# The last sums of a mixture-of-experts layer in PSUM, with ten chunks, and a tile loop that begins eight tiles earlier

### Which function is being tuned?

```python
scores = xt @ gate_w + gate_b
topv, topi = jax.lax.top_k(scores, 2)
gates = jax.nn.softmax(topv, axis=-1)
cw = zeros((t, 24)).at[arange(t)[:, None], topi].add(gates)
for e in range(24):
    h = gelu(xt @ w1[e] + b1[e])          # 128 -> 512
    y = h @ w2[e] + b2[e]                 # 512 -> 128
    out = out + cw[:, e:e+1] * y
return x + out
```

### What does the change do?

The final sums: there are ten chunks of 2, 4, 4, 4, 4, 4, 4, 4, 1 and 1 rows of tokens. For the first eight, TensorE multiplies x by the identity into eight PSUM banks, which starts when the last tile's result has been taken, and adds to each bank the weighed second result in the same way when ScalarE has made it. VectorE then multiplies the first result by its gate and adds the bank, straight into `x_all`. The last two chunks are done by VectorE alone, with two multiply-adds each. GpSimd has no part in the sums.

The loop: 24 tiles are written out instead of 32, and seven turns run in the loop instead of six. The waits that SyncE and ScalarE had at tile 24 (`n == EARLY`) now stand in front of the loop (`late`), still ahead of their work for tile 24. TensorE's wait stays in the step of tile 23.

```diff
--- before.py
+++ after.py
@@ -50,7 +50,11 @@
 TILES = (TOPK * T + NE * (P - 1)) // P
 UNROLL, SLOTS = 8, 8
 TILES = -(-TILES // UNROLL) * UNROLL
-CHUNK = 4
+CHUNKS = (2, 4, 4, 4, 4, 4, 4, 4, 1, 1)
+FIRST = tuple(sum(CHUNKS[:c]) for c in range(len(CHUNKS)))
+NC = len(CHUNKS)
+ON_PE = NC - 2
+assert sum(CHUNKS) == NT and ON_PE == 8
 PADR = 16
 EARLY = 24
 FIRST_LOADS, AHEAD = 2, 4
@@ -252,6 +256,8 @@
         pv_bank = pv[:, :, :].rearrange("p r s -> p (r s)")
         lead_banks = [pa, *(bank[:, :, :].rearrange("p t s -> p (t s)") for bank in s2)]
         next_banks = [*(bank[:, :, :].rearrange("p t s -> p (t s)") for bank in s1), pa]
+
+        sum_banks = [pv[:, :, :].rearrange("p r s -> p (r s)"), pa, pm, pb, *lead_banks[1:], *next_banks[:2]]
 
         def own_columns(i, first, n):
 
@@ -300,10 +306,10 @@
         tile_out = [sem(f"tile_out{i}") for i in range(SLOTS)]
         tT_full, tT_done, ridx_done, w1_done = sem("tT_full"), sem("tT_done"), sem("ridx_done"), sem("w1_done")
         h_full, gelu_done, y_full, y_done = sem("h_full"), sem("gelu_done"), sem("y_full"), sem("y_done")
-        back = [sem(f"back{i}") for i in range(NT // CHUNK)]
+        back = [sem(f"back{i}") for i in range(NC)]
+        both_full, first_st = sem("both_full"), sem("first_st")
         inv_all = sem("inv_all")
         weighed, summed, stored = sem("weighed"), sem("summed"), sem("stored")
-        final = [sem(f"final{i}") for i in range(2)]
 
         def wait(eng, s, value):
 
@@ -335,11 +341,13 @@
             for b in range(NB - 4, NB):
                 step(b, b % 2)
 
-        def tile_pipeline(eng, step):
-
-            turns, early = TILES // UNROLL, EARLY // UNROLL + 1
-            for n in range(early * UNROLL):
+        def tile_pipeline(eng, step, late=None):
+
+            turns, early = TILES // UNROLL, EARLY // UNROLL
+            for n in range(EARLY):
                 step(n // UNROLL, n % UNROLL)
+            if late:
+                late()
             with eng.Fori(early, turns - 1) as turn:
                 for k in range(UNROLL):
                     step(turn, k)
@@ -352,8 +360,16 @@
 
         def chunk(c):
 
-            n = CHUNK * TOPK * D
-            return w1[:, :, :].rearrange("p e f -> p (e f)")[:, c * n:(c + 1) * n].rearrange("p (t k d) -> p t k d", t=CHUNK, k=TOPK)
+            first, n = FIRST[c] * TOPK * D, CHUNKS[c] * TOPK * D
+            return w1[:, :, :].rearrange("p e f -> p (e f)")[:, first:first + n].rearrange("p (t k d) -> p t k d", t=CHUNKS[c], k=TOPK)
+
+        def chunk_rows(c):
+
+            return slice(FIRST[c], FIRST[c] + CHUNKS[c])
+
+        def in_bank(c, i, n):
+
+            return sum_banks[c][:, i * D:(i + n) * D]
 
         class Tile:
 
@@ -584,11 +600,12 @@
 
                 if n == 6:
                     load_last(NB - 1)
-                elif n == EARLY:
-                    sp.wait_ge(table_done, 2)
-                    for i in range(2):
-                        sp.wait_ge(sent[i], QT * TOPK * 16 * NB // 2)
-                    sp.wait_ge(pads_out, 32)
+            def late_tiles():
+
+                sp.wait_ge(table_done, 2)
+                for i in range(2):
+                    sp.wait_ge(sent[i], QT * TOPK * 16 * NB // 2)
+                sp.wait_ge(pads_out, 32)
 
             def step(turn, k):
                 t = Tile(turn, k, 0)
@@ -599,19 +616,19 @@
                 if not isinstance(t.n, int) or t.n >= AHEAD:
                     load_tile(t)
 
-            tile_pipeline(sp, step)
+            tile_pipeline(sp, step, late_tiles)
 
             for u in range(SLOTS):
                 sp.wait_ge(tile_out[u], 16 * (TILES // SLOTS))
             sp.wait_ge(w1_done, TILES)
             rv = results.rearrange("(t p k) d -> p t (k d)", p=P, k=TOPK)
-            for c in range(NT // CHUNK):
-                sp.dma_start(chunk(c).rearrange("p t k d -> p t (k d)"), rv[:, c * CHUNK:(c + 1) * CHUNK, :]).then_inc(back[c], 16)
+            for c in range(NC):
+                sp.dma_start(chunk(c).rearrange("p t k d -> p t (k d)"), rv[:, chunk_rows(c), :]).then_inc(back[c], 16)
             ov = out.rearrange("p (t d) -> p t d", t=NT)
-            for c in range(NT // CHUNK):
-                sp.wait_ge(final[c % 2], c // 2 + 1)
-                sp.dma_start(ov[:, c * CHUNK:(c + 1) * CHUNK, :], x_all[:, c * CHUNK:(c + 1) * CHUNK, :]).then_inc(stored, 16)
-            sp.wait_ge(stored, 16 * (NT // CHUNK))
+            for c in range(NC):
+                sp.wait_ge(summed, c + 1)
+                sp.dma_start(ov[:, chunk_rows(c), :], x_all[:, chunk_rows(c), :]).then_inc(stored, 16)
+            sp.wait_ge(stored, 16 * NC)
 
 
         @block.tensor
@@ -929,6 +946,16 @@
             tile_pipeline(pe, tile_step)
 
 
+            pe.wait_ge(y_done, TILES)
+            for c in range(ON_PE):
+                nc.tensor.matmul(in_bank(c, 0, CHUNKS[c]), ident, x_all[:, chunk_rows(c), :].rearrange("p t d -> p (t d)"),
+                                 start=True, stop=False, skip_group_check=True)
+            for c in range(ON_PE):
+                pe.wait_ge(weighed, c + 1)
+                nc.tensor.matmul(in_bank(c, 0, CHUNKS[c]), ident, chunk(c)[:, :, 1, :],
+                                 start=False, stop=True, skip_group_check=True).then_inc(both_full, 1)
+
+
         @block.scalar
         def _(act):
             def exponents(b, h):
@@ -1078,8 +1105,9 @@
                     normalise_rows(last, s, 1)
                 elif n == 9:
                     take_x2T(last, pv_bank)
-                elif n == EARLY:
-                    act.wait_ge(table_done, 2)
+            def late_tiles():
+
+                act.wait_ge(table_done, 2)
 
             def tile_step(turn, k):
                 t = Tile(turn, k, 0)
@@ -1094,15 +1122,15 @@
                                                 ACT.Gelu, bias=wts[:, bass.ds(e * FC + (W_B1 + c), 1)])
                 last.then_inc(gelu_done, 1)
 
-            tile_pipeline(act, tile_step)
+            tile_pipeline(act, tile_step, late_tiles)
 
             act.wait_ge(gate_st, 1)
             nc.scalar.activation(gtmp[:, 1, :], gtmp[:, 0, :], ACT.Exp).then_inc(gexp_done, 1)
             act.wait_ge(gate_st, 4)
-            for c in range(NT // CHUNK):
+            for c in range(ON_PE):
                 act.wait_ge(back[c], 16)
-                for i in range(CHUNK):
-                    t = c * CHUNK + i
+                for i in range(CHUNKS[c]):
+                    t = FIRST[c] + i
                     y = chunk(c)[:, i, 1, :]
                     last = nc.scalar.activation(y, y, ACT.Copy, scale=gates[:, t, 1:2])
                 last.then_inc(weighed, 1)
@@ -1599,19 +1627,23 @@
             dve.wait_ge(gate_st, 3)
             nc.vector.tensor_tensor(gates[:, :, 1], gtmp[:, 1, :], gates[:, :, 0], ALU.mult).then_inc(gate_st, 1)
             dve.wait_ge(gate_st, 4)
-            for c in range(NT // CHUNK):
+            for c in range(ON_PE):
                 dve.wait_ge(back[c], 16)
-                dve.wait_ge(weighed, c + 1)
+                dve.wait_ge(both_full, c + 1)
                 y = chunk(c)
-                for i in range(CHUNK):
-                    t = c * CHUNK + i
-                    last = nc.vector.scalar_tensor_tensor(y[:, i, 0, :], y[:, i, 0, :], gates[:, t, 0:1], y[:, i, 1, :],
+                for i in range(CHUNKS[c]):
+                    t = FIRST[c] + i
+                    last = nc.vector.scalar_tensor_tensor(x_all[:, t, :], y[:, i, 0, :], gates[:, t, 0:1], in_bank(c, i, 1),
                                                           ALU.mult, ALU.add)
                 last.then_inc(summed, 1)
-                if c % 2 == 1:
-                    dve.wait_ge(summed, c + 1)
-                    xs = x_all[:, c * CHUNK:(c + 1) * CHUNK, :]
-                    nc.vector.tensor_tensor(xs, xs, y[:, :, 0, :], ALU.add).then_inc(final[1], 1)
+            for c in range(ON_PE, NC):
+                dve.wait_ge(back[c], 16)
+                y, t = chunk(c), FIRST[c]
+                nc.vector.scalar_tensor_tensor(x_all[:, t, :], y[:, 0, 0, :], gates[:, t, 0:1], x_all[:, t, :],
+                                               ALU.mult, ALU.add).then_inc(first_st, 1)
+                dve.wait_ge(first_st, c + 1 - ON_PE)
+                nc.vector.scalar_tensor_tensor(x_all[:, t, :], y[:, 0, 1, :], gates[:, t, 1:2], x_all[:, t, :],
+                                               ALU.mult, ALU.add).then_inc(summed, 1)
 
 
         @block.gpsimd
@@ -1822,10 +1854,6 @@
                                              oob_is_err=False).then_inc(tile_out[t.slot], 16)
 
             tile_pipeline(pool, tile_step)
-            for c in range(0, NT // CHUNK, 2):
-                pool.wait_ge(summed, c + 1)
-                xs = x_all[:, c * CHUNK:(c + 1) * CHUNK, :]
-                nc.gpsimd.tensor_tensor(xs, xs, chunk(c)[:, :, 0, :], ALU.add).then_inc(final[0], 1)
 
 
 def kernel(**inputs):
```

### Where does the old version spend its time?

The page is one execution under the profiler, slowest core; times in us unless marked ns, Lnnn a source line. Parts: engine busy times, 40 slices in busy tenths (PEclk is TensorE's granted clock), DMA queues, the critical chain, the costliest instruction groups (busy, mean ns, idle before and its releaser), DMA issues.

```text
span 593.6 us, 16730 instructions
## 1 busy us (share of the span) xinstructions
PE 512.5 (86%) x4402; PEld 386.0 (65%) x4403; DVE 393.1 (66%) x1179; ACT 343.3 (58%) x881; POOL 345.9 (58%) x623
## 2 busy tenths in 40 slices
PE   7699889899899999999999887868799999999900
PEld 5566455566556655665566557867799998999800
DVE  7698678679778887887687725545455545555446
ACT  2157566677677677767665654433355545555642
POOL 6556564777667766776675454456445554555521
PEclk9999889999999999999999998898799999999965
DMA  6455455545544554455444483122332222221074
GB/s 227 143 152 159 149 153 164 150 137 154 163 127 139 150 172 138 137 168 160 132 140 137 132 260 108 51 64 74 142 77 67 61 55 56 61 62 46 1 243 181
DMA packets 66130, 75.53 MB, mean 127 GB/s; under 512 B 11874, under 2 KB 52459, under 8 KB 65696
## 3 DMA queue, kind: packets, MB, share of 16 engines
q1 hardware_dynamic: 59840, 62.13, 36.1%
q0 software_dynamic: 5152, 10.70, 5.2%
q10 hardware_dynamic: 1088, 2.10, 1.2%
HBM read 50.99 MB, written 25.08 MB: 128 GB/s over the span
## 4 chain that ended last, share of the span: by engine, by line
PE 56%; issue 9%; DVE 8%; DMA 8%; SPq 6%; POOL 5%; ACT 2%; another core or an unknown queue 2%; ACTq 1%; POOLq 0%; DVEq 0%
PE s L899 13%; PE s L907 12%; PE pv L656 7%; PE s L625 6%; PE s L644 5%; DVE mx L1118 3%; SPq L435 2%; DMA w<-mrow 2%; PE pb L681 2%; DVE w L1608 2%; PE pb L697 2%; PE pb L682 1%; DMA w<-parts_out 1%; DMA parts_out<-qkp 1%
## 5 line engine op out<-in xcount | busy, mean ns | idle before, releaser
L1118 DVE TENSOR_REDUCE mx<-s 128x2 f32<-128x512 f32 x256 | 172.6, 684 | 66.9 <-PE s L625 64.4
L938 ACT ACTIVATE pr<-s 128x512 f32<-128x512 f32 x256 | 146.4, 589 | 82.1 <-PE s L644 76.5
L1093 ACT ACTIVATE pr<-s,wts 128x128 f32<-128x128 f32 x352 | 100.7, 369 | 93.8 <-PE s L899 72.5
L1820 POOL DMA_INDIRECT results<-pr,ridx x88 | 94.0, 1068 | 87.6 <-DVE pr L1289 55.3
L644 PE MATMUL s<-w 75*128 75x256 bf16 x512 | 99.3, 275 | 9.7 <-DMA w<-mrow 5.2
L625 PE MATMUL s<-w 72*128 72x256 bf16 x512 | 99.8, 276 | 7.6 <-DVE mx L1118 4.1
L907 PE MATMUL s<-w,pr 128*128 x704 | 96.8, 282 | 10.3 <-ACT pr L1093 5.4
L907 PEld LDWEIGHTS s<-w,pr 128*128 128x128 f32 x704 | 88.7, 198 | 11.6 <-issue 11.6
L1702 POOL DMA_INDIRECT dispatched<-pay,pos x64 | 63.9, 998 | 31.6 <-issue 11.1
L625 PEld LDWEIGHTS s<-w 72*128 72x128 bf16 x512 | 40.7, 100 | 49.8 <-DVE mx L1118 29.6
L656 PE MATMUL pv<-pr,vm 128*32 128x256 f32 x1024 | 71.5, 398 | 0.5 <-ACT pr L938 0.5
(11 more groups left out here) (209 smaller groups left out, 814.8 us busy)
## 6 DMA issues: line engine op xcount, KB each, us to landing
w<-in_w SPq DMA_DIRECT2D x20, 512.0 KB, 4.0
w<-parts_out SPq DMA_DIRECT2D x32, 288.0 KB
w<-parts_out SPq DMA_DIRECT2D x96, 96.0 KB
parts_out<-qkp SPq DMA_DIRECT2D x16, 384.0 KB
tin<-dispatched SPq DMA_DIRECT2D x88, 66.0 KB
weighed_out<-weighed_sb SPq DMA_DIRECT2D x16, 256.0 KB
w<-results SPq DMA_DIRECT2D x8, 512.0 KB, 7.6
outT<-weighed_out SPq DMA_DIRECT2D x16, 128.0 KB
```

The lines of the kernel that those rows point to most:

```text
L938: nc.scalar.activation(pr[h // NG % 2][:, h % NG, :, :], s2[h % 2][:, :, :], ACT.Exp, scale=SCALE).then_inc(exp_done, 1)
L1093: last = nc.scalar.activation(hT[t.pair][:, c, :], hps[t.pair][:, :, :].rearrange("p a s -> p (a s)")[:, c * P:(c + 1) * P], ACT.Gelu, bia ...
L1118: nc.vector.tensor_reduce(mx[j % 2][:, :, g], s1[h % 2][:, :, :], AX.X, ALU.max).then_inc(max_done, 1)
L1820: nc.gpsimd.indirect_dma_start(results, bass.IndirectOffsetOnAxis(ap=ridx[t.slot][:, 0:1], axis=0), yo[t.slot], None, bounds_check=TOPK * ...
```

### How long did it take before?

| | us |
|---|---|
| median of three runs | 598.53 |
| lowest, highest | 596.14, 602.67 |
| the profiled execution | 595.82 |
| its span, first to last instruction | 593.6 |

### Did it help?

The edit saved 1.0% of the run time.

| | before | after |
|---|---|---|
| median of 20 runs each | 601.12 | 595.19 |
| lowest run | 594.47 | 588.51 |
| span of the profiled execution | 593.6 | 590.9 |

The ratio is 0.990, with a 95% interval from 0.987 to 0.993: 4.2 to 7.8 us less. The forecast was 1.5 us less. The sign held; the amount was four times what I had said. The time also lies inside the stated 594.0 to 600.8, but by luck: that range was built on 598.53 for the kernel before, which measured 601.12 here. As a difference the range was 4.5 us less to 2.3 more, and 5.9 less lies outside it.

The account below looks back on a forecast made before the run. TensorE was taken to bound the tiles, and VectorE, at 1.92 us per chunk against loads every 1.50, the tail. Tail -2.45 plus loop +0.9 gave -1.5 us: 597.0 from a median of 598.53, range 594.0 to 600.8.

Parts of the forecast that it names:

- the last store and the program's end: Reading of the 5.75 us from VectorE's last instruction at 587.85 to the end of the span at 593.6.
- the end is 587.85 - 585.4 = 2.45 us earlier: Tail: VectorE's last instruction moves from 587.85 to 585.4, and the end comes 2.45 us earlier.
- GpSimd's four adds removed: Tail: without GpSimd beside them, four VectorE multiply-adds take 1.14 us; a chunk had taken 1.92.
- at most -0.4: End of the tail: last store of 64 KB instead of 256 taken as 0, at most 0.4 us less.
- bounds for the tail: Tail change of -2.45 us, at most -2.9, at least -0.4 with a slow last matmul and a gap in the loads.
- VectorE's part, -2.45: Tail: VectorE no longer falls behind the loads and ends some 22 us behind the last tile's result instead of 24.4.
- a fall in the tail: TensorE's clock falling to half behind 571, likelier than not, taken as 0 at the end; half clock there had chance 0.2.
- The loads: +0: Tail: the same 4 MB in ten transfers instead of eight, bytes setting the rate: 0, or +0.9 with a gap.
- The loop: +0.9: Tiles 24 to 31 as a loop turn: +0.7 for the turn, +0.2 for the jump in; bounds +0.5 and +2.0.
- the third rival: Loop: the new turn meets a stall like ScalarE's 2.54 us, net +1.0, 599.5 us; chance 0.14.
- the fourth rival: Loop: part of the body is fetched again at every jump, +8.7 less 1.5, 605.7 us; chance 0.04.
- Only the fetches lie above that and no case below: Beyond about 1% (6 us), only repeated fetches counted as slower; chances faster 0.04, same 0.90, slower 0.06.

Follow-up runs that it names:

- three adds: Kernel before with only GpSimd's last add of x moved to VectorE, three left on GpSimd: 586.87 us against 594.99, ratio 0.986.
- late add: Changed kernel plus one tiny GpSimd add on an unused tile, behind the last chunk that goes over TensorE: 590.72 us against 593.28 for before, ratio 0.994.
- early add: Changed kernel plus one tiny GpSimd add on an unused tile, behind the third chunk: 587.67 us against 594.99 for before, ratio 0.985.
- old loop: Changed kernel's final sums with 32 tiles written out and six loop turns: 587.88 us against 593.28 for before, ratio 0.991.
- eight-chunk kernel: Changed kernel with eight chunks of four rows, all over TensorE, instead of ten chunks: 588.89 us against 594.99 for before, ratio 0.980.
- new loop with the old sums: Kernel before with the loop beginning at tile 24 and its own final sums: 593.81 us against 593.28, ratio 0.998.
- repeat of the changed kernel: Changed kernel unaltered, run again beside the version with 4 KB packets and eight chunks: 592.45 us against 597.12 for before, ratio 0.985.
- last version with both changes: Changed kernel with 4 KB load packets and eight chunks of four rows: 588.52 us against 597.12 for before, ratio 0.988.

### Why was the prediction right in sign and wrong in size?

- The step that failed is the reading of the last 5.75 us, "the last store and the program's end", and with it "the end is 587.85 - 585.4 = 2.45 us earlier", which carried them over unchanged. Of the 5.7 us, 2.0 were the last store and 3.4 were GpSimd's DRAIN behind it. The term "GpSimd's four adds removed" was worth 3.3 us at the end (5.7 against the 2.4 of three adds), and I had priced it only by what it did to VectorE. The store, taken at 0 with "at most -0.4", gave the full 0.4. The late add, the early add and the three adds show the DRAIN's part from both sides. The instructions of the program's end would have shown it beforehand: 8209 ns at 585.1, with SyncE done at 589.9. The sum would then have been -2.45 - 3.3 - 0.4 + 0.9 = -5.2.
- The range held as a time only because the kernel before came out 2.6 us longer than its three runs had it. Its own bounds for the tail, -2.9 and -0.4, were missed: the tail gave -6.2.
- VectorE's part, -2.45: right, and the mechanism with it. 21.9 us were measured in three profiles (changed, old loop, early add), 22.8 and 23.1 in two others where the loads came later. The terms: 1.12 for four multiply-adds from PSUM (1.14 taken), 1.30 for the two one-row chunks (1.3) and 1.13 for a matmul of 512 columns with its drain (0.89 + 0.17 taken). The x matmuls were covered, with less to spare than thought.
- The clock: a fall in the tail was called likelier than not. It came in one of the eight profiles with the new sums, in the eight-chunk kernel, with the slow matmuls, the return and the missing effect as described. The strict reading of the rule in the Trainium skill (TensorE: Matmul & The Clock Gate, Part 1), half clock through the whole tail, did not come true in any run.
- The loads: +0 was right for ten transfers, but for the wrong reason; the packets' size matters, not only the bytes.
- The loop: +0.9 was too much. The gap between tiles 24 and 25 grew by 0.4, to 1.06 us, above the 1 us that I had named as a sign of being wrong; the pair of turns became 0.2 shorter. I had priced the new turn in part as a first turn, but then the old first turn is a first turn no more, and its extra 0.6 us went away. Times: 0.998 (0.994 to 1.002).
- The stall in the new turn, the third rival, did not come: 16.2 us. What the forecast did not have is a clock fall in the tiles, 1.6 us in the changed kernel's profile (last section). It came in four of the eight profiles with the new loop and in none of the four with the old one. Whether the new loop favours it is not shown; the times of the new loop with the old sums, 0.998 (0.994 to 1.002), show no loss.
- The repeated instruction fetches of the fourth rival did not come either. One packet of q8 moved between 466 and 532 us of the changed kernel, where before had none; the turn that it fell in took 16.0 us. The window of the forecast left out the first loop turn of before, which had two such packets.
- The chances. "Only the fetches lie above that and no case below" was wrong: the DRAIN was a case below. 0.04 for faster was far too little beside a measured gain of 1.0%.

### What carries over to other kernels?

Look at what stands between the last computing instruction and the span's end, engine by engine: the chain of waits stops before it. If GpSimd works near the end of a program, its close can be what the end waits for; give its last instructions to another engine, or move them ahead by some 7 us, before rebuilding anything else. How much that is worth is bounded by the next thing that ends: here the last store. An add given to GpSimd is not free for VectorE when VectorE's instruction beside it reads two inputs from SBUF.

### What did the runs show of the hardware?

- GpSimd's closing DRAIN lasted 8.2 us with a last add of 1.30 us, 7.1 with one of 0.24 and 8.05 with an indirect DMA of 0.97 whose DRAIN record starts 0.2 us before it. In all twelve profiles it ends 6.8 to 6.9 us behind the end of GpSimd's last instruction. ScalarE's lasted 1.3 us, VectorE's 0.4 to 1.0, SyncE's 0.013. The Trainium skill (VectorE: DVE Perf Modes, The DRAIN you can't avoid) says that the DRAINs of the program's start and end take about 12 ns on all five engines; here that holds for SyncE's 13 ns alone. What GpSimd does in that time the runs do not show; a program without any indirect DMA was not tried.
- In every kernel the tiles stall between the transposes of tiles 53 and 57: these four steps take 1.4 to 4.6 us more than 4 x 1.92. In before ScalarE waits 2.54 us there, although the four matmuls it needs had been finished 1.9 us earlier by the trace. This stall is in all profiles, old and new loop, and its cause stays open. The second part of it, in the four profiles with over 4 us, is TensorE's clock. In the changed kernel TensorE idles 2.00 us behind tile 53, and from the transpose of tile 54 to that of tile 55 the grant is at 1.2 GHz for nearly all of the window (0.53):

```profile
490.00:494.40 4.40, 2.40 (x19) 2.06 (x18) 1.04 (x4) 2.28 (x8) 2.16 (x2) 1.00 0.20 51
494.40:498.00 3.60, 3.58 (x18) 3.54 (x18) 1.14 (x4) 1.14 (x4) 0.97 (x1) 0.53 0.16 47
```

That tile took 3.57 us instead of the 2.00 in before, which kept the full grant there. Behind it the grant is 1.00 again. In the repeat of the changed kernel, in the late add and in the last version with both changes it took 3.46 to 3.59, in all other profiles 2.0 to 2.6.
